# A three-stage kernel: the token stage's two joints in another arrangement, the first token pass in another step order, fc2's output in two PSUM tensors by turns

### What does this kernel compute?

```python
y = x + dcnv3(layer_norm(x, ln1_g, ln1_b), dw_w, dw_b, off_w, off_b, mask_w, mask_b, inp_w, inp_b, out_w, out_b)
h = layer_norm(y, ln2_g, ln2_b)
h = jax.nn.gelu(h @ fc1_w.T + fc1_b, approximate=False)
t = y + (h @ fc2_w.T + fc2_b)
...
Q, K, V = n @ Wq.T + bq, n @ Wk.T + bk, n @ Wv.T + bv      # n = _ln_t(t), per token
scores = jnp.einsum('bti,btj->btij', Q, K) * scale         # 64 x 64 for each token
t = t + jnp.einsum('btij,btj->bti', jax.nn.softmax(scores, axis=-1), V)
...
probs = jax.nn.softmax(xf @ gate_w + gate_b, axis=-1)      # xf = _ln_t(t), 8 experts
top2_vals, top2_idx = jax.lax.top_k(probs, 2)
cw = jnp.zeros((N, Ee)).at[jnp.arange(N)[:, None], top2_idx].add(top2_vals)
h = jax.nn.gelu(xf @ w1 + bb1, approximate=False)          # for every expert
out = acc + we[:, None] * (h @ w2 + bb2)                   # t + out is the result
```

### What was edited?

The last sample store and the load of the last two tiles go from the end of the convolution block into the token block; the earlier samples are loaded one block sooner, and the small memsets and the addition of the output bias to x are done during the convolution. In the first token pass TensorE and VectorE take their tiles in another order within a step, fc2 writes `tm2` or `tm3`, and the preparation of attention group 0 stands inside the pass, its diagonals on VectorE. Norm, transposes and gate of expert tile 0 stand inside the attention loop. ScalarE has three activations into `unread` that load a function table.

```diff
+def load_samples(sp, samp_dram, tokens_in, done):
+
+    for b in range(NTB):
+        if block_start(done - 1) < token_end(b) <= block_start(done):
+            m, first = rows_of(b), first_column(b)
+            sp.dma_start(tokens_in.s_in[0:m, first:first + columns(b)], of_tile(samp_dram, b)).then_inc(tokens_in.samp_loaded[b], 16)
+
+
+def store_samples(sp, samp_dram, tokens_in, t):
+
+    sp.wait_ge(tokens_in.sums_collected, (t + 1) * G)
+    m = tile_tokens(t)
+    sp.dma_start(samp_dram[block_start(t):block_start(t + 1)].rearrange("(l p) c -> p l c", p=m),
+                 tokens_in.samp[0:m, t % 2, 0:tiles(t)]).then_inc(tokens_in.samp_stored, 16)
...
-                if g == 6 and t >= 2:
+                    store_samples(sp, samp_dram, tokens_in, t - 1)
+                if g == 6 and t >= 1:
                     sp.wait_ge(s_store, 16 * (t + 1))
-                    load_samples(t - 1, t - 2)
-            sp.wait_ge(s_store, 16 * NBLK)
-            load_samples(NBLK - 1, NBLK - 2)
-            store_samples(NBLK - 1)
-            sp.wait_ge(s_store, 16 * (NBLK + 1))
-            load_samples(NBLK, NBLK - 1)
...
+            V.memset(tokens_in.half_power[:], -0.5).then_inc(s_init, 1)
+            V.memset(tokens_in.x_in[TP // 2:TP, NCOL - 1], 0.0).then_inc(s_init, 1)
+            V.memset(tokens_in.s_in[TP // 2:TP, NCOL - 1], 0.0).then_inc(s_init, 1)
...
+            def bias_x(b):
+                n, first = columns(b), first_column(b)
+                pool.wait_ge(tokens_in.x_loaded[b], 16)
+                x = tokens_in.x_in[:, first:first + n]
+                Q.tensor_tensor(x, x, tokens_in.rows[:, 0:1].to_broadcast([TP, n, C]), ALU.add).then_inc(tokens_in.x_biased, 1)
...
+                    if t == 4 and g % 2 == 0 and g // 2 < NTB:
+                        if g == 0:
+                            pool.wait_ge(tokens_in.consts_loaded, 16 * len(tokens_in.weights))
+                            pool.wait_ge(s_init, 3)
+                        bias_x(g // 2)
...
+        tm3 = pa.enter_context(nc.psum_tensor("tm3", [128, 2, NT, C], F32))
...
+        T_UNIT, L_UNIT = NU - 4, NU - 3
+
+        def mlp_out(b):
+            return tm3 if b in (1, 3) else tm2
...
-            for dst, name in LATE:
+            store_samples(sp, samp_dram, tokens_in, NBLK - 1)
+            for dst, name in LATE[:4]:
+                sp.dma_start(flat(dst[:]), d[name]).then_inc(s_late, 16)
+            sp.wait_ge(tokens_in.samp_stored, 16 * (NBLK + 1))
+            load_samples(sp, samp_dram, tokens_in, NBLK)
+            for dst, name in LATE[4:]:
...
                 pe.wait_ge(s_g1, 2 * b + 2)
-                wait(pe, s_u2, b)
+                wait(pe, s_u2, b - 1 if b < NTB - 2 else b)
+                tm = mlp_out(b)
                 for l in range(columns(b)):
                     at = slice(l // 2 * TP, (l // 2 + 1) * TP)
-                    mm(tm2[:, 0, l, :], g1[:, b % 2, 0, l % 2, at], w_fc2[:, 0, :], True, False)
-                    i = mm(tm2[:, 0, l, :], g1[:, b % 2, 1, l % 2, at], w_fc2[:, 1, :], False, True)
+                    mm(tm[:, 0, l, :], g1[:, b % 2, 0, l % 2, at], w_fc2[:, 0, :], True, False)
+                    i = mm(tm[:, 0, l, :], g1[:, b % 2, 1, l % 2, at], w_fc2[:, 1, :], False, True)
...
-            pe.wait_ge(s_init, MEMSETS)
+            pe.wait_ge(s_init, EARLY_MEMSETS)
             for t in range(NTB + 5):
+                if 0 <= t - 1 < NTB:
+                    out_projection(t - 1)
+                if t < NTB:
+                    samp_transposes(t)
                 if 0 <= t - 2 < NTB:
                     h_transposes(t - 2)
-                if t < NTB:
-                    samp_transposes(t)
-                if 0 <= t - 1 < NTB:
-                    out_projection(t - 1)
+                if 0 <= t - 3 < NTB:
+                    fc2(t - 3)
+                if 0 <= t - 2 < NTB:
+                    fc1(t - 2)
                 if 0 <= t - 5 < NTB:
                     n_transposes(t - 5)
-                if 0 <= t - 2 < NTB:
-                    fc1(t - 2)
-                if 0 <= t - 3 < NTB:
-                    fc2(t - 3)
-                if t == NTB + 3:
+                if t == NTB + 1:
                     project(0)
             for n in range(NU):
                 q, k = divmod(n, GU)
...
                     sums(n - 1)
                 if k == 2 and q >= 1:
                     permute(q - 1)
+                if n == T_UNIT:
+                    c_transposes(0)
+                if n == L_UNIT:
+                    gate(0)
             sums(NU - 1)
             permute(NG - 2)
+            hidden(0, 0)
+            gate_transposes(0)
             permute(NG - 1)
-            for c in range(-1, NTB + 1):
+            for c in range(NTB + 1):
                 for e in range(E):
                     k = c * E + e
-                    if 0 <= c < NTB and e % 2 == 0:
+                    if 0 <= c < NTB and e % 2 == 0 and k:
                         hidden(c, e // 2)
...
+            A(unread[:], half_power[:, 0:1], ACT.Gelu)
             for t in range(NTB + 5):
                 if 0 <= t - 2 < NTB:
                     h_copy(t - 2)
...
                     nt_copy(t - 5)
                 if 0 <= t - 2 < NTB:
                     gelus(t - 2)
-            act.wait_ge(s_late, LATE_CONSTS)
-            prepare(0)
+                if t == NTB + 1:
+                    A(unread[:], half_power[:, 0:1], ACT.Exp)
+                if t == NTB + 1:
+                    act.wait_ge(s_late, LATE_CONSTS)
+                    prepare(0)
             for n in range(NU):
                 q, k = divmod(n, GU)
                 exps(n, 0)
                 exps(n, 1)
                 if k == 0 and q + 1 < NG:
                     prepare(q + 1)
-            for c in range(-1, NTB + 1):
+                if n == T_UNIT:
+                    c_copy(0)
+                if n == L_UNIT + 1:
+                    gate_exp(0)
+            A(unread[:], half_power[:, 0:1], ACT.Gelu)
+            gate_copies(0)
+            for c in range(NTB + 1):
                 for e in range(E):
...
+            def first_diagonals():
+
+                dve.wait_ge(s_pr, PRS)
+                for k in range(GU):
+                    i = V.tensor_tensor(qd[:, 0, k], zq[:, k].unsqueeze(1).to_broadcast([TP, 8, C]),
+                                        slot[:, 0].unsqueeze(2).to_broadcast([TP, 8, C]), ALU.mult)
+                i.then_inc(s_qd, 1)
...
+            def zeros_and_ones():
+                V.memset(vst[:], 0.0).then_inc(s_init, 1)
+                V.memset(g_w[:], 0.0).then_inc(s_init, 1)
+                dve.wait_ge(s_init, EARLY_MEMSETS + 2)
+                for h in range(2):
+                    V.memset(vst[h * C:(h + 1) * C, :, :, h, :, 1], 1.0).then_inc(s_init, 1)
+
+            for t in range(1, NTB + 5):
                 if t - 1 < NTB:
                     first_sum(t - 1)
                     norm_first("h", t - 1)
-                if t >= 4:
+                if 0 <= t - 5 < NTB - 1:
+                    norm_second("n", t - 5)
+                if 0 <= t - 4 < NTB:
                     second_sum(t - 4)
                     norm_first("n", t - 4)
                 if t - 1 < NTB:
                     norm_second("h", t - 1)
-                if t >= 4:
-                    norm_second("n", t - 4)
-            dve.wait_ge(s_late, LATE_CONSTS)
-            prepare(0)
+                if t - 4 == NTB - 1:
+                    norm_second("n", NTB - 1)
+                if t == 2:
+                    zeros_and_ones()
+                if t == NTB + 2:
+                    dve.wait_ge(s_late, LATE_CONSTS)
+                    prepare(0)
+                    first_diagonals()
             for n in range(NU):
                 q, k = divmod(n, GU)
                 if k == 1 and q + 1 < NG:
                     prepare(q + 1)
+                if n == L_UNIT + 1:
+                    gate_first(0)
+                if n == L_UNIT + 2:
+                    gate_second(0)
                 if n:
                     collect(n - 1)
                 if k == 3 and q >= 1:
                     attend(q - 1)
-            norm_first("c", 0)
-            norm_second("c", 0)
+                if n == T_UNIT - 3:
+                    norm_first("c", 0)
+                if n == T_UNIT - 2:
+                    norm_second("c", 0)
             collect(NU - 1)
             attend(NG - 2)
             attend(NG - 1)
-            for c in range(-1, NTB + 1):
+            norm_first("c", 1)
+            norm_second("c", 1)
+            for c in range(NTB + 1):
...
-            pool.wait_ge(s_init, MEMSETS)
             pool.wait_ge(s_const, CONSTS)
-            for b in range(2):
-                bias_x(b)
+            pool.wait_ge(s_init, EARLY_MEMSETS)
+            nc.gpsimd.memset(nt[C:C + 1], 1.0).then_inc(s_ones, 1)
+            pool.wait_ge(s_ones, 1)
             for k, (kind, b) in enumerate(NORMS):
```

(50 more changed lines are left out.)

### What does the profiler show before the change?

One profiled execution on the slowest core, in us unless ns is written; L12 is line 12 of the kernel. 1 busy time (PEld: TensorE's weight loads), 2 busy tenths in 40 slices (PEclk: granted clock), 3 DMA queues, 4 the chain that ended last, 5 costly groups with the idle time before them and its releaser, 6 DMA issues. The chain is left out here.

```text
span 1353.4 us, 26003 instructions; the slowest of 8 cores (1341.8 to 1353.4 us)
## 1 busy us (share of the span) xinstructions
PE 1206.9 (89%) x9169; PEld 990.8 (73%) x9169; DVE 1138.8 (84%) x4087; ACT 1040.8 (77%) x1087; POOL 705.2 (52%) x871
## 2 busy tenths in 40 slices
PE   5798889898999899999989999999859699995998
PEld 3788889888889898888989998899847333332344
DVE  7699998999989999999999999999846387876763
ACT  3799898898888888889889799999623577773554
POOL 2899987777777754554454455555334232320000
PEclk9999999999999999999999999999966699996998
DMA  1898999887988888899878799999510000001344
GB/s 39 195 226 215 232 239 229 217 225 215 229 221 224 218 220 226 208 228 229 236 214 217 194 242 222 226 235 236 127 32 1 1 1 1 1 1 63 131 135 139
DMA packets 67995, 226.31 MB, mean 167 GB/s; under 512 B 24193, under 2 KB 26331, under 8 KB 67859
## 3 DMA queue, kind: packets, MB, share of 16 engines
q1 hardware_dynamic: 67864, 224.64, 65.6%
HBM read 221.09 MB, written 3.53 MB: 166 GB/s over the span
## 5 line engine op out<-in xcount | busy, mean ns | idle before, releaser
L507 PE MATMUL t_ps<-tab,hx 112*124 112x116 f32 (+1 forms) x7200 | 843.5, 277 | 67.7 <-DVE acc L832 52.2
L507 PEld LDWEIGHTS t_ps<-tab,hx 112*124 112x124 f32 (+1 forms) x7200 | 813.0, 190 | 106.4 <-DVE acc L832 85.1
L832 DVE CUSTOM_DVE_ANT_0 t_ps<-t_ps,hy 124x261 f32<-124x261 f32 (+1 forms) x1600 | 637.3, 461 | 58.5 <-PE t_ps L507 57.9
L616 ACT ACTIVATE ab<-ab,hat_bias 112x1488 f32<-112x1488 f32 (+1 forms) x336 | 459.6, 1405 | 43.2 <-DMA ab<-px_dram 42.2
L873 POOL TENSOR_TENSOR dy<-iota_y,py 128x522 f32<-128x522 f32 x224 | 221.0, 987 | 300.8 <-DVE hx L789 300.7
L832 DVE DVE_READ_ACCUMULATOR2_ANT acc<- 124x1 f32 (+1 forms) x1600 | 225.1, 141 | 0.0
L897 POOL TENSOR_TENSOR hy<-dy,mask 128x522 f32<-128x522 f32 x224 | 213.5, 974 | 10.7 <-ACT dy L610 7.7
L789 DVE TENSOR_SCALAR hx<-ab 112x1488 f32<-112x1488 f32 (+1 forms) x224 | 209.1, 933 | 10.0 <-ACT ab L616 9.9
L624 ACT ACTIVATE hx<-ab 112x1488 f32<-112x1488 f32 (+1 forms) x112 | 147.0, 1312 | 15.2 <-PE t_ps L507 14.9
L1396 ACT ACTIVATE e<-s_ps 128x1024 f32<-128x1024 f32 x98 | 95.0, 1021 | 42.2 <-PE s_ps L1167 42.1
L606 ACT ACTIVATE dy<-dy 128x1044 f32<-128x1044 f32 (+1 forms) x112 | 108.6, 970 | 18.4 <-POOL dy L873 18.4
(11 more groups left out here) (162 smaller groups left out, 918.0 us busy)
## 6 DMA issues: line engine op xcount, KB each, us to landing
ab<-px_dram SPq DMA_DIRECT2D x192, 651.0 KB, 6.9
ab<-px_dram SPq DMA_DIRECT2D x144, 504.0 KB, 7.4
gates<-g_dram SPq DMA_DIRECT2D x28, 512.0 KB, 6.0
px_dram<-px_raw SPq DMA_DIRECT2D x4, 279.0 KB
x_in<-in_x_dram SPq DMA_DIRECT2D x6, 128.0 KB, 8.6
s_in<-samp_dram SPq DMA_DIRECT2D x6, 128.0 KB, 7.7
out_dram<-o_sb SPq DMA_DIRECT2D x6, 128.0 KB, 6.0
px_dram<-px_raw SPq DMA_DIRECT2D x3, 216.0 KB
```

What stands on the lines that cost most here:

```text
L507: i = nc.tensor.matmul(t_ps[0:m, n % 2, p, 0:YC], hx[:, g % 2, first:first + m], tab[:, g * YC:(g + 1) * YC], start=True, stop=True)
L616: nc.scalar.activation(v, v, ACT.Abs, bias=hat_bias[:, 0:1]).then_inc(s_ab, 1)
L832: i = V.tensor_tensor_reduce(out=tv, in0=tv, in1=hy[0:m, g % 2, l], scale=1.0, scalar=0.0, op0=ALU.mult, op1=ALU.add, accum_out=acc[0:m, g ...
```

### How fast was the old version?

| what | value |
|---|---|
| median time | 1353.29 us |
| profiled execution: its time, span of its slowest core (core 4) | 1355.15 us, 1353.4 us |
| convolution stage, to the last write of `samp` | 0 to 979.4 us |
| first token pass, from there to the first scores | to 1065.0 us |
| attention, to the start of its last sums | to 1223.5 us |
| experts and output | to 1353.4 us |
| 980 to 1060 us: PE busy, DVE busy | 56.8 us, 41.9 us |
| 1230 to 1353 us: PE busy, DVE busy | 106.1 us, 73.5 us |

### What happened to the run time?

Change in run time: -1.7%.

| | before | after |
|---|---|---|
| median of 4 runs | 1352.99 us | 1330.65 us |
| fast runs, ratio after/before | | 0.9831, 95% interval 0.9813 to 0.9848 |
| span of the profiled execution, slowest core | 1353.4 us | 1330.0 us (core 5) |

The account below looks back on a forecast made before the run. The prediction took latency from handovers, not an engine, to bound the kernel around the change. 1353.3 - 24 (to first scores) - 14 (second joint) + 3 (loop) = 1318 us, less 2 for the clock: 1316 us, range 1303 to 1331.

Parts of the forecast that it names:

- the pass: First token pass: 57 us of TensorE work plus some 4 us to fill, with group 0's preparation inside it.
- the second joint: Last attention sums to first gated hidden tile, 24.9 us before: gates made in the loop save 14 us, gating near 1234.
- From the last write of the samples to the first scores: End of convolution through first token pass: first scores at about 1041 us instead of 1065, 24 us saved.
- The first joint: Last sample write to first transpose: 5.3 us falls to about 0.8, 4.5 us saved.
- the pass nears the work of its fullest engine: First token pass: projection ahead and two fc2 outputs bring it near TensorE's 57 us at the clocks granted before.
- 64 us of TensorE work at half clock: First token pass, slow clock case: an fc2 takes 3.61 us and the first scores come near 1055 us.
- The one at full clock: First token pass, fast clock case: VectorE's 42 us and its diagonals put the first scores near 1035 us.
- can go about 2 us after the last sums: Behind the attention loop: with gates made in the loop, their store goes about 2 us after the last sums.
- The price in the attention loop: Attention loop: norm and gate put some 6.5 us on VectorE, of which 3 us count as cost.
- The clock behind the joints: Behind both joints: denser work may hold the clock higher, for another 2 us saved.
- The way to the other side: Attention: clock at half for 45 us costs some 43 us against 38 saved, about 1358 us; slower given 0.02.

### Why the prediction came true only in part

The time, 1330.65 us, lies inside the range given (1303 to 1331 us) by 0.35 us, less than the spread of its own four executions (1328.5 to 1331.8): that it does not lie outside is luck. 37 us were forecast from 1353, 22.3 came. The direction was right, and so were the places where time would be won and lost; the sizes of four terms were not, and in three of them (the pass, the second joint, the attention loop) the mechanism was in part another.

The main cause of the gain is the first token pass: from the first transpose of the samples to the first scores it took 62.6 us instead of 79.4. With the old order of work within a step put back, and nothing else, it took 74.2 us and the kernel 0.9890 of the kernel before instead of 0.9831, so 11.6 of the 16.8 us are the step order. With the preparation of attention group 0 moved behind the pass it took 68.0 us: 5.4 us are that by the stage, though the kernel's time hardly moved (0.9838 of the kernel before, with overlapping intervals). The two make 17.0 us, which leaves nothing for the earlier addition of the output bias and the earlier table loads, if the parts add up; neither was run by itself. The order needs the second PSUM tensor for fc2: with one tensor and the new order the pass took 77.8 us, longer than the 74.2 with the old order and two tensors (the kernels, 0.9906 and 0.9890 of the kernel before, have overlapping intervals). Neither the order without the tensor nor the tensor without the order brings the 11.6 us; the pair does. The old order with one tensor was not run with group 0's preparation inside the pass.

**From the last write of the samples to the first scores: 24 us forecast, 21.6 measured.** The first joint, from the last write to the first transpose, was right: 5.3 us to 0.8 forecast, 5.5 to 0.7 measured. The pass was forecast as TensorE's 57 us of work plus 4 us to fill, that is as bound by one engine. That the pass nears the work of its fullest engine is the step that failed, and that its sum nearly held is luck, since two errors cancel: on the slowest core TensorE was busy for 50.5 of 65.3 us instead of 57, at a granted clock of 0.68 instead of 0.63, and idle for 14.8 instead of 4. Of the idle time, 5.1 us are one wait for a norm that stands behind group 0's preparation on VectorE, 4.2 the waits of the other transposes for their norm, and 2.0 the wait for GELUs; with the GELUs put ahead of ScalarE's copy the pass fell by another 2.9 us, to 59.7, and the kernel to 0.9783 of the kernel before. The pass is still bound by handovers. One of the prediction's bounds does not add up either: by its own terms, 64 us of TensorE work at half clock put the scores near 1048 us (979.4 + 0.8 + 64 + 4), not 1055. The one at full clock, 1035 us, comes to 1030 with VectorE's 42 us, the 4.05 us of diagonals and 4 us to fill.

**The second joint, expert tile 0's norm, transposes and gate moved into the attention loop: 14 us forecast, 7.4 measured; this is the largest miss.** The failed step is that the store of the gates "can go about 2 us after the last sums". It went 8.05 us after them. The gate weights were written after 2.3 us, but their transposes stand on TensorE behind two other things: the permutation of group 11, which waited 2.96 us for VectorE's reductions, and the first pair of hidden matmuls, 2.08 us at half clock. The Trainium skill, "PSUM — Partial Sum Buffer", section "Engine vs sequencer instructions", says that matmuls start and complete in program order; this trace agrees, the ready transposes start at 1214.87 us, when the 2.08 us of hidden matmuls are through. No run put the transposes ahead of them. The way from the store to the first gated hidden tile was nearly the same as before, 6.7 us against 6.4, so that this tile came 14.8 us after the last sums instead of 24.9. (The forecast's own 2 and 6.4 us give 1232 us for it, not the 1234 that it went by.) Behind it TensorE was occupied by the next pair of hidden matmuls, another 2.08 us, so that the experts' second layer began 2.8 us after the gated tile began, instead of 0.7.

**The price in the attention loop: 3 us forecast, 4.7 measured, and for another reason.** The forecast priced VectorE's added work, some 6.5 us, at 3. The work moved in costs 0.6 us. The rest is a norm that stands ahead of an attention sum, by which TensorE waits 2.39 us instead of 0.82 (with the norm one unit later the wait was 0.82 again), and a fall of TensorE's clock to half behind that wait, on all eight cores. The fall costs some 2.5 us: with the norm one unit later the loop took 159.6 us on cores without it and 162.1 at the median of those with it. With norm, transposes and gate put back behind the loop, the two stretches that they touch took 186.5 us together against 180.8, so on balance moving them brings about 5.7 us by the stages (3.1 by the kernel's ratio, with overlapping intervals). Of the 11 us forecast for it on balance, the two profiles before and after show 2.7: in the kernel before, no core had that fall, while with them put back seven of eight cores had it.

**The clock behind the joints: 2 us forecast, 0.6 measured.** The stage of the experts took 101.1 us instead of 101.7, which is not clear of its spread: in the six runs made from the changed kernel its median was 101.2 to 102.6 us.

These four make 12 of the 14.7 us that the time lies above the forecast; the rest is the difference between stages, which are medians over the cores of one execution, and the time, which goes by the slowest core: by the stages 24.9 us were gained, by the time 22.3.

**The way to the other side, half clock for 45 us of the attention, did not occur**: the granted clock was 0.50 over the first 5 us behind the first scores and at 1.00 within 11 us, within 9 before, though the attention of the slowest core started 20 us earlier.

### What carries over to other kernels?

When an in-order engine's step is reordered so that work for the next tile goes ahead of work that waits, look for the buffer that the old order had kept nearly free: here TensorE waited 2.6 us for fc2's output tensor in the old order and 8.1 in the new one, and with the new order the pass took 77.8 us with one tensor and 62.6 with two. A prediction that a pipeline "nears its fullest engine" has to name the waits that go and the ones that stay; here a third of TensorE's old idle time went and two thirds stayed (23.5 to 14.8 us). And a result that is ready early on one engine helps only as far as its consumer's place in the next engine's queue: read that queue's order, not only the data's readiness.

### What did the runs show of the hardware?

TensorE's clock fell to half near the end of the attention behind a wait of only 0.82 us, on 7 of 8 cores in one run (loop 161.3 to 161.8 us), on 4 of 8 in another, and on none of 8 in the kernel before (159.0 us), with the same matmuls just around it: the sums behind the wait took 1.93 us where it fell and 1.07 where it did not. The cores without the fall in those two runs were those whose clock had risen earlier at the start of the loop, 145 us before (granted clock 0.64 to 0.74 over the second 5 us of the loop, against 0.50 to 0.58 on those that fell); before, all cores had 0.64 to 0.72. Behind a wait of 2.39 us, in the change, it fell on all eight cores, with 0.50 to 0.71 over those 5 us. That the phase decides was not tested by a run of its own. The Trainium skill, "TensorE: Matmul & The Clock Gate", section "What's actually happening", says that the activity is judged in a window that runs freely, so that the moment of a change depends on where the work meets it; that the same code falls on one core and not on another agrees with this. A fall cost 2 to 3 us here (loops of 161.3 to 161.8 us against 159.0, and of 161.9 to 162.7 against 159.6), some three times the wait of 0.82 us ahead of it.
